# Local attention layers in two phases: all projections, then rounds of four heads

### What does this kernel compute?

```
h = shift_token(x)                       # second half of the channels from the token before
q, k, v = split(h @ wqkv, 3)             # 3 x 512
q = l2norm(q) * qs;  k = l2norm(k) * ksc
q, k = rotary_xpos(q, k)                 # q*cos*scale + rotate_half(q)*sin*scale; k with 1/scale
sim = einsum('bhwid,bhwjd->bhwij', 8*q, k of this and the previous window)   # 128 x 256
attn = softmax(where(mask, -max, sim))
o = einsum('bhwij,bhwjd->bhwid', attn, v of both windows)
x = x + o @ wo
```

### Which lines change?

Both local layers now run in two phases, and the tensors of all windows are kept (`xq`, `xk`, `qt`, `kt`, `v` for all five or six windows, in part in buffers that earlier stages have left free).

Phase 1 projects all windows. q, k and v all come out tokens on partitions, two products of 512 columns each, straight from `g_YL`. The rotation is two halves by VectorE with a table that holds the signs, the layer's scales and the factor 8 (`ctab`, built by GpSimd in the mixing stage once its loads are there); GpSimd adds the two parts. The squares are summed by VectorE from ScalarE's copy, and the root is 11 small steps of VectorE for the first blocks together and 11 for the rest (`root`). Keys are multiplied with their norm on GpSimd; the queries' norm goes into the exponential's scale. Keys and queries are turned by TensorE, four blocks each, and copied.

Phase 2 is ten rounds of four heads. Round R turns its weights and multiplies them with v, and computes the scores of round R+2, the maxima with the mask added on VectorE. Half of a round's weights are multiplied with the inverse sums on GpSimd, half on VectorE.

The order written out for phase 1 (k, v, q by window; window -1 only in layer 0):

- TensorE: k-1, k0, v-1, q0, k1, v0, q1, k2, v1, q2, k3, turn k-1, v2, turn k0, q3, turn q0, k4, v3, scores(0), turn k1, q4, turn q1, v4, scores(1).
- VectorE: rotate and `sums` of windows -1, 0, 1; the first root's steps between rotate_k(2), rotate_q(2), sums(2), rotate_k(3), its last step behind that; rotate_q(3), sums(3), rotate_k(4), maxima and limits of round 0, rotate_q(4), sums(4); the second root's steps between maxima and limits of round 1, then inverse and normalise of round 0.
- GpSimd: key and query sums of windows -1, 0, 1, key_sum(2), then key_norm(-1), key_norm(0), and so on.

Core of the diff (what it replaces is in the functions printed above):

```diff
+                def project_k(b):
+                    pe.wait_ge(s_rdk, max(0, kb(b) - 1))
+                    project(p_k[b % 2], wk, b, s_pk)
...
+                def turn_keys(b):
+                    pe.wait_ge(s_nrk, kb(b) + 1)
+                    pe.wait_ge(s_xe, key_turn(b))
+                    turn(p_x, xk[:, b + 1, :], s_tx)
...
+                def turn_weights(R, e):
+                    pe.wait_ge((s_prp, s_prd)[e], R + 1)
...
+                for R in range(NR):
+                    a, r = divmod(R, RN)
+                    turn_weights(R, 0)
+                    turn_weights(R, 1)
+                    if R + 2 < NR:
+                        scores(R + 2)
+                    if r == 0 and a + 2 < NA:
+                        turn_keys(a + 2)
+                    if r == 1 and a + 2 < NA:
+                        turn_queries(a + 2)
+                    if r == 0 and a > 0:
+                        output(a - 1)
+                    values(R)
+                output(NA - 1)
...
+                def square_k(b):
+                    act.wait_ge(s_pk, kb(b) + 1)
+                    act.wait_ge(s_ss, kb(b))
+                    act.activation(sq[:, 1, :], p_k[b % 2][:, :], ACT.Square).then_inc(s_sk, 1)
...
+                for R in range(NR):
+                    a, r = divmod(R, RN)
+                    if r == 0 and a > 0:
+                        sums_copy(a - 1)
+                    turned(R)
+                    if R + 1 < NR:
+                        exps(R + 1, 0)
+                    if r == 1 and a + 2 < NA:
+                        query_copy(a + 2)
+                    if R + 1 < NR:
+                        exps(R + 1, 1)
+                sums_copy(NA - 1)
...
+                def key_norm(b):
+                    pool.wait_ge(s_ak, kb(b) + 1)
+                    pool.wait_ge(s_nt, rooted(b))
...
+                def maxima(R, e):
+                    a, r = divmod(R, RN)
+                    mk = mask[:, 0 if a else 2 - halo, :]
+                    dve.wait_ge(s_sc, 2 * R + e + 1)
+                    dve.wait_ge(s_ex, max(0, 4 * (R - 2) + 2 * (e + 1)))
+                    for mi in range(MH):
+                        dve.tensor_tensor_reduce(sc[:, R % 2, e, mi, :], p_s[e][:, mi * KW:(mi + 1) * KW], mk, 1.0, -3.0e38, ALU.add, ALU.max,
+                                                 mx[:, R % 2, e, mi:mi + 1]).then_inc(s_tt, 1)
...
+                def inverse(R, e):
+                    dve.wait_ge(s_ex, 4 * R + 2 * (e + 1))
...
+                for R in range(NR):
+                    a, r = divmod(R, RN)
+                    turned(R)
+                    if R + 1 < NR:
+                        inverse(R + 1, 0)
+                    if R + 2 < NR:
+                        maxima(R + 2, 0)
...
+                        maxima(R + 2, 1)
...
+                        limits(R + 2, 0)
...
+                        limits(R + 2, 1)
...
+                    if r == 0 and a + 2 < NA:
+                        key_copy(a + 2)
+                    if r == 0 and a > 0:
+                        add(a - 1)
+                    if R + 1 < NR:
+                        inverse(R + 1, 1)
+                        normalise(R + 1)
...
+                pool.wait_ge(s_load, 16 * len(ahead))
+                for layer in range(2):
+                    scales = g["gam"][:, layer, :].rearrange("p (o x) -> p o x", o=1).to_broadcast([P, OWN // WIN + 1, 4 * DH])
+                    pool.tensor_tensor(g["ctab"][:, layer, :, :], g["tab"][:, :, :], scales, ALU.mult).then_inc(s_tab, 1)
```

More of the change, by code:

```diff
@@ L1292, in _, with window_stage @@
                 dve.tensor_copy(g["FAC"][:, :], p_r[:, NSL:2 * NSL]).then_inc(s_low, 1)
-def window_stage(nc, g, d, tag, n_win, skip=0, ahead=()):
+def window_stage(nc, g, d, tag, layer, halo, ahead=()):
     with ExitStack() as ctx:
         s = Scope(nc, ctx, tag)
-        KW, RN = 2 * WIN, 2
+        NA, KW, RN = OWN // WIN, 2 * WIN, 2
         MH = HM // RN
[L1303 to L1322, removed]
@@ new lines, in window_stage @@
+        NR, NT, NC = NA * RN, NA + 1, NA + halo
+        EARLY = 2
+        wq, wk, wv, wo = (g[f"{tag}_{n}"] for n in "wq wk wv wo".split())
+        mask, tab = g["mask"], g["ctab"][:, layer]
+        t2q, t2k = (g["li_wq"][:, k, :] for k in range(2))
+        sq, pt = g["li_wk"], (g["li_wv"], g["li_wo"][:, :, :].rearrange("p (e a) b -> p e (a b)", e=2))
+        sc = g["X"][:, :, :].rearrange("p r (e m n) -> p r e m n", e=2, m=MH)
+        pr = g["Y"][:, :, 0:T].rearrange("p r (e m n) -> p r e m n", e=2, m=MH)
@@ L1325, in window_stage, with kb @@
         YL, Z = g["YL"], g["Z"]
[L1326 to L1344, removed]
+        def kb(b):
+            return b + halo
@@ new lines, in _ @@
+                if halo:
+                    key_sum(-1)
+                for b in range(EARLY):
+                    key_sum(b)
+                    query_sum(b)
+                key_sum(2)
+                if halo:
+                    key_norm(-1)
+                key_norm(0)
+                query_sum(2)
+                key_sum(3)
+                key_norm(1)
+                query_sum(3)
+                key_sum(4)
+                query_sum(4)
+                normalise(0)
+                key_norm(2)
@@ L1377, in _ @@
+                normalise(1)
+                key_norm(3)
+                normalise(2)
+                key_norm(4)
+                for R in range(3, NR):
+                    normalise(R)
             @block.tensor
             def _(pe):
[L1379 to L1388, removed]
@@ L1416, in scores, with project @@
-                def scores(i, r):
-                    a = att(i)
-                    if r == 0:
[L1420 to L1425, removed]
+                def project(p_x, w_x, b, sem):
+                    for k in range(DK):
+                        ins = pe.matmul(p_x[:, :], tokens(b, k), w_x[:, k, :], start=(k == 0), stop=(k == DK - 1))
+                    ins.then_inc(sem, 1)
@@ new lines, in prepare @@
+                def prepare(b):
+                    for part in range(3):
+                        rotate_k(b, part)
+                    if b >= 0:
+                        for part in range(3):
+                            rotate_q(b, part)
+                    sums(b)
+                for b in range(-halo, EARLY):
+                    prepare(b)
+                for x in range(3):
+                    root(0, x)
+                    rotate_k(2, x)
+                for x in range(3):
+                    root(0, 3 + x)
+                    rotate_q(2, x)
@@ new lines, in _ @@
+                root(0, 6)
+                sums(2)
+                for x in range(3):
+                    root(0, 7 + x)
+                    rotate_k(3, x)
+                root(0, 10)
+                for part in range(3):
+                    rotate_q(3, part)
+                sums(3)
+                for part in range(3):
+                    rotate_k(4, part)
+                maxima(0, 0)
+                maxima(0, 1)
+                limits(0, 0)
+                limits(0, 1)
+                for part in range(3):
+                    rotate_q(4, part)
@@ L1671, in routed_stage @@
+                add(NA - 1)
 def routed_stage(nc, g, d):
@@ L2394 @@
     d = dict(t)
-    for name in ("idb", "mqk", "mkq", "mask"):
+    for name in ("idb", "mqk", "mkq"):
         d[name] = t[name].bitcast(BF16)
```

530 lines of the change are left out of this document (283 added, 247 removed).

### What did one profiled run look like?

How to read it: one execution, slowest core, us unless ns; L and a number is a source line. 1 busy time by engine, 2 the same in 40 slices (tenths; PEclk the granted TensorE clock), 3 DMA queues, 4 the chain that set the end, 5 groups by cost and what they waited for, 6 DMA issues and landing times. The chain is left out here.

```text
span 1008.6 us, 12258 instructions; the slowest of 8 cores (965.6 to 1008.6 us)
## 1 busy us (share of the span) xinstructions
PE 819.2 (81%) x4376; PEld 504.1 (50%) x4376; DVE 455.8 (45%) x1019; ACT 395.8 (39%) x844; POOL 98.8 (10%) x113
## 2 busy tenths in 40 slices
PE   4797389999976899878977383889977978999697
PEld 2383134443323777755545131556645655665464
DVE  1537556774223445653075534266642214455122
ACT  2320044446643333421232343566733325555231
POOL 0005000000000000000000000343300023222000
PEclk9965578889997899876999887899997877888787
DMA  7358900000030000001000070500000000000000
GB/s 217 105 146 149 248 12 3 1 2 3 1 126 1 1 1 1 1 2 42 1 1 1 24 227 4 174 2 1 1 1 1 0 1 1 1 1 1 1 1 26
DMA packets 29515, 38.55 MB, mean 38 GB/s; under 512 B 5080, under 2 KB 20056, under 8 KB 29328
## 3 DMA queue, kind: packets, MB, share of 16 engines
q1 hardware_dynamic: 29456, 37.78, 14.0%
HBM read 31.75 MB, written 5.92 MB: 37 GB/s over the span
## 5 line engine op out<-in xcount | busy, mean ns | idle before, releaser
L774 ACT ACTIVATE ca_pt<-ca_p_s 128x512 f32<-128x512 f32 (+3 forms) x192 | 79.7, 494 | 112.9 <-PE ca_p_s L686 94.7
L790 DVE TENSOR_REDUCE ca_mp<-ca_p 128x1 f32<-128x512 f32 (+3 forms) x152 | 80.5, 558 | 44.3 <-PE ca_p L664 22.0
L664 PE MATMUL ca_p<-ca_ks,ca_qs 96*128 96x512 bf16 (+3 forms) x152 | 56.5, 393 | 20.2 <-issue 14.2
L683 PE MATMUL ca_p_s<-ca_qs,ca_ks 99*128 99x512 bf16 (+3 forms) x192 | 55.8, 362 | 2.3 <-DMA ca_qs<-ca_mt 2.1
L1547 ACT ACTIVATE lo_pr<-lo_p_s,lo_nm 128x256 f32<-128x256 f32 x80 | 36.9, 473 | 35.8 <-DVE lo_nm L1615 35.8
L664 PEld LDWEIGHTS ca_p<-ca_ks,ca_qs 96*128 96x128 bf16 x152 | 15.7, 107 | 62.8 <-issue 32.6
L695 PE MATMUL ca_p_o<-ca_pt,ca_vg 128*32 128x512 f32 (+3 forms) x384 | 44.8, 542 | 0.7 <-DVE ca_osb L813 0.7
L1615 DVE TENSOR_REDUCE lo_nm<-lo_p_s 128x2 f32<-128x512 f32 x40 | 25.8, 686 | 33.6 <-PE lo_p_s L1430 33.5
L2171 DVE SCALAR_TENSOR_TENSOR ml_hh<-ml_p_a,g_ml_vec,ml_ge 128x320 f32<-128x320 f32 x24 | 13.2, 551 | 59.0 <-ACT ml_ge L2138 59.0
L1386 PE MATMUL lo_p_q<-lo_gx,g_lo_wq 128*128 128x128 f32 x176 | 27.2, 319 | 15.2 <-POOL lo_gx L1362 15.2
L2138 ACT ACTIVATE ml_ge<-ml_p_g,g_ml_vec 128x320 f32<-128x320 f32 x24 | 12.7, 527 | 64.4 <-PE ml_p_g L2102 64.4
(11 more groups left out here) (329 smaller groups left out, 1755.2 us busy)
## 6 DMA issues: line engine op xcount, KB each, us to landing
part_dram<-sp_part SPq DMA_DIRECT2D x12, 256.0 KB, 3.0
g_ml_w<-in_mlp_w_dram SPq DMA_DIRECT2D x2, 1536.0 KB, 14.2
ca_qs<-part_dram SPq DMA_DIRECT2D x18, 128.0 KB, 9.5
ca_ks<-part_dram SPq DMA_DIRECT2D x18, 128.0 KB, 10.0
v_dram<-sp_v SPq DMA_DIRECT2D x2, 1024.0 KB, 5.3
g_wmod<-in_wmod_dram SPq DMA_DIRECT2D x1, 1536.0 KB, 11.5
ca_vg<-v_dram SPq DMA_DIRECT2D x3, 512.0 KB, 12.7
g_tab<-in_tab_dram SPq DMA_DIRECT2D x1, 1536.0 KB, 12.1
```

Of the source, the lines that this page charges most:

```text
L664: ins = pe.matmul(bank[:, 0:c1 - c0], qs[r][0:R0, j, t * P:(t + 1) * P], ks[r][0:R0, j, c0:c1], start=True, stop=not diag)
L683: ins = pe.matmul(p_s[j][:, c0:512], ks[u][0:R0 + 3, j, kt * P:(kt + 1) * P], qs[u][0:R0 + 3, j, n * 512 + c0:(n + 1) * 512], start=True, ...
L774: act.activation(pt[:, st % 2, j, c0:512], p_s[j][:, c0:512], ACT.Exp).then_inc(s_ex, 1)
L790: dve.tensor_reduce(mp[:, t, c, j:j + 1], bank[:, 0:c1 - c0], AX_X, ALU.max).then_inc(s_mx[n % 2], 1)
```

### What were the times without the change?

| | |
|---|---|
| time, median of 3 runs | 983.3 us (981.03 to 992.1) |
| profiled execution, slowest core (core 5) | span 1008.6 us |
| TensorE busy in it | 819.2 us, 81% |
| VectorE, ScalarE, GpSimd busy | 455.8, 395.8, 98.8 us |
| local layer 0, core 5 | 627 to 754 us |
| local layer 1, core 5 | 817 to 942 us |

### What was expected?

TensorE bounds the steady window before; afterwards each phase has its own chain. Savings of 34 us (core 5) and 23 (core 6) give 27.5, less 9 for clock is 18.5: 983.3 becomes 965 (953 to 973), range 942 to 996.

### What happened to the run time?

The kernel now needs 3.0% less time.

The changed kernel takes 960.1 us (median of 5 runs, 951.7 to 970.0) against 981.0 (median of 5, 979.3 to 992.1). The ratio is 0.9701 [0.9617, 0.9786]; runs in which one half of the chip was held at a lower clock are left out of it, which is why it says 29 us (0.0299 x 981) where the medians say 21.

The account below looks back on a forecast made before the run.

Parts of the forecast that it names:

- TensorE bound before: Local layers before the change: TensorE bounds the steady window, 19.0 us at full clock; mask products about 1 us of it.
- Phase 1, layer 0: From layer entry to the end of normalise(0): 50 us, with TensorE waiting 5 us at turn_keys(-1).
- Phase 1, layer 1: Same stretch in layer 1, without k-1 and v-1 and with a shorter wait: 45 us.
- The round: Phase 2 chain per round: 5.95 us, or 7.06 with key copy and add; mask-and-maximum 0.50 us each.
- Rival 2: Mask-and-maximum in the rounds runs at half rate, 0.92 instead of 0.50 us, costing 34 us: 999 us; chance 0.12.
- The clock in phase 2: Lower TensorE clock in odd rounds, where only turns run: bounds 0 and 22 us, taken as 9.
- rival 1: The clock falls in all rounds: 13 us more, 978 us, up to 985 with a longer wait; chance 0.22.
- Sum on a core at full clock: Whole local layers: layer 0 50 + 56 + 6 = 112 us, layer 1 45 + 56 + 5 = 106 us.
- From cores to the median: Core 5 saves 34 us, core 6 saves 23; the median, 0.41 of the way between them, saves 27.5.
- Rival 3: VectorE instructions overlap, 8 us, and the 0.81 clock costs little on the slow die: 940 to 953 us; chance 0.15.
- ctab: Two added GpSimd products in the mixing stage, 7.6 us of work: 0 cost, or at most 2 us.
- Buffer waits (rival 4): Waits between single buffers add 1 us to each window's chain and round, 15 us per layer: 993 us; chance 0.08.

Follow-up runs that it names:

- e8: The kernel before the change, without the four bf16 mask products of each window, so nothing is masked: 970.1 us, ratio 0.9898.
- e4: The changed kernel plus spare products, results unread, in TensorE's waits before the first turned keys, before the rounds and in round 0: 944.9 us, ratio 0.9649.
- e2: The changed kernel with ScalarE's first two exponentials of round R+1 ahead of its copy of round R's turned weights: 946.4 us, ratio 0.9658.
- e1: The changed kernel with projections k3, v2, q3 and k4 issued before the first turn in Phase 1: 944.8 us, ratio 0.9643.
- e9: The changed kernel with projections ahead of turns, exponentials ahead of the copy, and spare products before the rounds and in round 0: 931.2 us, ratio 0.948.
- e6_norm_dve: The changed kernel with GpSimd's half of the weights' normalisation moved to VectorE: 966.1 us, ratio 0.9858.

### Why was the prediction right in its direction and too small in its size?

The direction, the place and the new bound were right; 965 against 960.1 is closer than the working deserves, because errors that partly cancel stand in it; against 952, which the ratio gives (0.9701 x 981), it is 13 us too slow. Point by point:

- **TensorE bound before:** right, shown by e8 (0.95 us per window for mask products that I put at 1).
- **Phase 1, layer 0:** 50 us predicted, normalise(0) ends 49.7 after the entry (666.87 - 617.17). The wait at turn_keys(-1) was 5.6 instead of 5, and the low clock behind it and the later waits was real.
- **Phase 1, layer 1:** the first step that failed. I took 45 us; it is 40.0 (822.4 - 782.4). I had left in the 3.5 us for half clock at the entry, but the first projection of layer 1 took 1.95 us: the MLP ahead of it keeps TensorE busy up to 1.39 us before. That is 3.5 of the 5 us. The wait was 3.85, shorter than in layer 0, as expected; the rest is small differences.
- **The round:** 7.06 and 5.95 predicted; 6.05 and 5.12 measured from end to end of normalise (682.95, 689.00, 694.12). Mask-and-maximum was sized at 0.50 and follows its predecessor after 0.345: the accumulator's read (83 ns) is there, but the next instruction starts beside it (685.61, 685.96). Four of them make 0.62 of the 0.83 us by which a round is shorter. Another 0.17 is a slip: the terms that I wrote for a round (2.45, 0.16, four times 0.50, 0.32, 0.16 and 0.69) add up to 5.78, not 5.95. Rival 2 (0.73 and over) is refuted. The exponentials went the other way, 590 instead of 473 ns, but the part of the round up to them took only 0.1 more (2.54 from 689.00 to 691.54, predicted 2.45).
- **The clock in phase 2:** the term of the sum that missed most. I took 9 us, in the odd rounds. On core 4 the rounds of layer 0 from 678 to 716 ran at 1.00, so it was 0 there. The low clock that cost came behind the waits at the turn from projections to rounds, in 667 to 678 (0.53), and is inside the 53.6 us of the rounds. By e4 the filling gives back 3.7 and 5.3 us per layer, and my Phase 1 held 1.6 for it. That 3.7 and 5.3 add up to my 9 is chance, as they lie in another place. In the Trainium skill, "TensorE: Matmul & The Clock Gate", Part 4: PE-mode transpose, says that a transpose doesn't count as busy time in the same way. I had let that stand for the odd rounds' stretches of turns, and the traces agree only now and then. Core 0 in layer 1, TensorE:

```profile
837.76 0.66 PE L1443 MATMUL lo_p_t<-g_ident,g_Y 128*128 128x128 f32 x4 [0.49 <-POOL g_Y L1396]
839.65 0.66 PE L1443 MATMUL lo_p_t<-g_ident,g_Y 128*128 128x128 f32 x4 [1.24 <-DVE g_Y L1726]
840.24 1.88 PE L1475 MATMUL lo_p_s<-lo_kt,lo_qt 64*128 64x256 f32 x8
```

  Here the clock fell behind turns and waits of only 0.49 and 1.24 us, and the scores took 1.88 instead of 1.13; cores 1, 3, 5 and 6 show the same in layer 1. The same stretch of layer 0 (681.12 to 683.59 on core 4) kept the full clock. The cost was small: late in layer 1 one more fall made the output at 874.12 on core 0 take 3.16 us, and two adds there lie 10.10 us apart, where they are 8.96 on core 3. So the mechanism of rival 1 exists, but not in every round; its size, 13 us more, is refuted.
- **Sum on a core at full clock:** layer 0 was to take 112 + 4.5, layer 1 106 + 4.5; they take 109.1 and 100.7 (core 4: 49.7 + 53.6 + 5.8, and 40.0 + 54.3 + 6.4). Of the 17 us, 5 are Phase 1 of layer 1, 13 the rounds with the clock term, and the tails, 12.2 instead of 11, give 1.2 back.
- **From cores to the median:** I weighed core 5's and core 6's saving by where the median lay between their spans, which added 4.5 us to core 6's 23 and hid part of what was too small. Between cores of like clock the saving was 30 us, against 14 by my terms for core 6 (23 - 9). The loss of the 0.81 is not the change's doing: before with all cores at 0.88 to 0.90 took 977 to 983 us as well. Rival 3 (940 to 953) named one of the true causes, instructions that overlap, and its size fits the 952. Its other half was that the 0.81 clock costs little once VectorE and ScalarE are the bound. One stretch bears on it: core 4 was granted 0.81 from 868 to 881 in layer 1 (core 5 too), and its last two periods took 9.42 and 7.72 us against 8.96 and 7.34 in layer 0, 5% more. In the kernel before, 0.81 made a window 21.94 us instead of 19.03, 15% more. That speaks for it, but from 13 us alone. What e4 shows to be dear is another thing, the lower of the two levels behind waits.
- **ctab:** right, 0: 6.8 us of products instead of 7.6, and from the start of VectorE's last instruction to the entry of layer 0 it is 18.2 to 19.3 us on the eight cores, where it was 18.4. **Buffer waits (rival 4):** not seen as such; the one that cost, ScalarE's copy ahead of its exponentials, I had priced in the round (0.60), without asking whether it had to stand there. e2 shows that it hadn't.

What stays open: why cores 2 to 5 ran the whole of layer 1 at 0.76 to 0.81 in the profiled execution of before, and after only single stretches were granted 0.81; why the clock fell in some rounds and not in others with the same instructions; and how much of e1's gain is the shorter wait and how much the clock.

### What carries over to other kernels?

When a bound engine is relieved, write down the chain of the engines that become late next, step by step and with start-to-start times, and look in each in-order queue for work that is ready behind an instruction that isn't: here two such places were worth 17 us (0.9523 against 0.9701 of 981), where the change itself had brought 29. Once such a place is mended, look again, as another engine can become late: behind e2 it was TensorE's scores. The waits of TensorE of 3.4 to 5.6 us cost twice here, once as idle time and again at half clock behind them, and products put into them paid (e4, e9). A phase that starts right behind busy work needed no start-up allowance here (1.95 us for its first projection).

### What did the runs show of the hardware?

- Mask, sum and running maximum in one VectorE instruction of 256 elements take 421 ns, and 345 from start to start with the read of its accumulator between.
- A scale per partition costs ScalarE 92 ns more per exponential of 256 columns than a constant (590 against 498).
- GpSimd's product of 512 elements with a broadcast operand takes 1042 ns, with a full one 1269.
- While GpSimd multiplies, a small VectorE instruction with two SBUF inputs can be held, as in the first of these rows, at 665 us beside normalise on GpSimd; the second is the like one without. In e6_norm_dve, where GpSimd has no such product, the instruction at the first place took 0.21 us. Core 4, layer 0:

```profile
665.03 1.01 DVE L1691 TENSOR_TENSOR lo_tn<-lo_rn 128x48 f32<-128x48 f32 x1
...
671.10 0.20 DVE L1691 TENSOR_TENSOR lo_tn<-lo_rn 128x48 f32<-128x48 f32 x1
```
